# Another order of a windowed-attention transformer's software-pipelined loop on four engines, and all softmax scaling on POOL

## The edit

The order of the calls in `body` is another on PE, DVE, ACT and POOL; the assignment of stages to PSUM slots and the table `USES` go with it, and POOL runs three pairs ahead rather than four. All four `weights` of a pair are on POOL (before: two on POOL, two on DVE). On SP the shift of x2 of the pair before is issued between the two shifts of v. Some waits move: the copy of x to the shifted buffer waits for the last v matmuls of the pair before, the first k (not q) matmul waits for the layer's weights, the table of the rotary factors is waited for before the first rotary product of q and k of a tile 0, and the sums of squares wait for k at b = 0 and q at b = 1. What is computed, and every instruction's shape, is the same.

In the diff below the lines taken out of the four bodies are left out (the order before is in the listing above); a body as it stands after the change is its lines with a blank or a plus in front.

```diff
--- before.py
+++ after.py
@@ -918,8 +918,8 @@
         def shifts(p):
             shift_v(p, 0)
+            shift_x2(p - 1)
             shift_v(p, 1)
-            shift_x2(p - 1)
         def layer(l, more):
             for p in range(max(2, 2)):
@@ -1037,32 +1037,35 @@
                                op=ALU.mult).then_inc(tab_ready, hi - lo)
         def body(i):
+            if on(i + 1):
+                add(i + 1, 1, 0)
+                weights(i + 1, 0, 0)
             if on(i):
                 variance(i)
+            if on(i + 1):
+                weights(i + 1, 0, 1)
+            if on(i + 3):
+                gather(i + 3)
+            if on(i):
                 deviation(i)
+            if on(i + 2):
+                add(i + 2, 0, 1)
+            if on(i):
+                add_bias(i)
+            if on(i + 2):
+                add(i + 2, 0, 0)
             if on(i + 1):
+                table(i + 1)
+                weights(i + 1, 1, 1)
                 weights(i + 1, 1, 0)
             if on(i + 2):
+                norms(i + 2, 0, 0)
                 norms(i + 2, 0, 1)
...
                 norms(i + 2, 1, 1)
                 add(i + 2, 1, 1)
-        steps(pool, 4, body)
+                norms(i + 2, 1, 0)
+        steps(pool, 3, body)
     @block.scalar
     def _(act):
@@ -1074,7 +1077,7 @@
         def turned_x(p, at):
+            after(act, v_done, 2 * p)
             act.wait_ge(xs_edge, p + 1)
             act.wait_ge(xT_done, p + 1)
             act.activation(xsT[0:HALF, 0:2 * P], at[0:HALF, 0:2 * P], ACT.Copy)
@@ -1099,7 +1102,7 @@
         def copy_v(p, b, at):
             n = 2 * p + b
             act.wait_ge(v_done, n + 1)
-            after(act, pv_done, n - 1)
             after(act, vs_ready, 16 * VS_DMAS * n)
             act.activation(V[:, b, :, :].rearrange("p e (h d) -> p e h d", h=HP),
                            at[:, :].rearrange("p (h e d) -> p e h d", h=HP, e=2), ACT.Copy).then_inc(v_copied, 1)
@@ -1182,54 +1185,53 @@
             ins.then_inc(gl_ready, 1)
         def body(i):
+            if on(i + 1):
+                expo(i + 1, 1, 0)
+                attended(i + 1, 0, slot[1])
+            if on(i + 2):
+                square_q(i + 2, 1, slot[0])
+            if on(i):
+                x2_last(i)
+            if on(i + 2):
+                copy_v(i + 2, 0, slot[2])
+                square_k(i + 2, 1, slot[3])
+            if on(i + 1):
+                turned_p(i + 1, 1, slot[1])
+            if on(i + 2):
+                k_edge(i + 2, 0)
+            if on(i):
+                affine(i, slot[1])
+            act.preload_act_table(ACT.Gelu)
             if on(i + 3):
                 x_edge(i + 3)
...
             if on(i + 1):
+                attended(i + 1, 1, slot[0])
+            if on(i + 2):
+                turned_q(i + 2, 0, slot[1])
+            if on(i):
+                gated(i, slot[2])
             if on(i + 2):
                 turned_k(i + 2, 0, slot[0])
+            act.preload_act_table(ACT.Exp)
             if on(i + 3):
                 turned_x(i + 3, slot[3])
             if on(i + 2):
                 expo(i + 2, 0, 0)
                 expo(i + 2, 0, 1)
+                copy_v(i + 2, 1, slot[0])
                 turned_k(i + 2, 1, slot[3])
             if on(i + 3):
+                square_k(i + 3, 0, slot[2])
+            if on(i + 2):
+                k_edge(i + 2, 1)
+                turned_q(i + 2, 1, slot[0])
+                turned_p(i + 2, 0, slot[1])
             if on(i + 3):
+                square_q(i + 3, 0, slot[3])
             if on(i + 1):
                 centred(i + 1)
+            if on(i + 2):
+                expo(i + 2, 1, 1)
         steps(act, 3, body)
@@ -1251,6 +1253,8 @@
             dve.wait_ge(q_done if b == 0 and which == 0 else (sq_q, sq_k)[which], n + 1)
             if zero(p):
                 dve.wait_ge(tab_ready, BT)
+            elif b == 0 and (not isinstance(p, int) or p >= 4):
+                dve.wait_ge(tab_ready, p - 3 + BT)
             dve.tensor_tensor(out=qk[:, b, which, :].rearrange("p (h d) -> p h d", d=HD),
                               in0=at[:, :].rearrange("p (h d) -> p h d", d=HD),
@@ -1268,7 +1272,7 @@
         def sums(p, b, which):
             n = 2 * p + b
             h = slice(HEADS * which, HEADS * which + HEADS)
-            if b == 0 and which == 0:
+            if ((1, 0), (0, 1))[which][b]:
                 dve.wait_ge((sq_q, sq_k)[which], n + 1)
             dve.tensor_reduce(ss[:, b, h, 0], squares[:, which, :].rearrange("p (h d) -> p h d", d=HD),
                               AX_X, ALU.add).then_inc((ssq_sum, ssk_sum)[which], 1)
@@ -1372,80 +1376,69 @@
                               op=ALU.add).then_inc(x_new, 1)
         def body(i):
...
+            if on(i + 1):
+                totals(i + 1, 1, 1)
+                inverse(i + 1, 1, 1)
+                totals(i + 1, 1, 0)
+            if on(i + 2):
+                floor(i + 2, 0, 0)
+            if on(i + 1):
+                inverse(i + 1, 1, 0)
+            if on(i + 2):
+                sums(i + 2, 0, 1)
+                rope_cos(i + 2, 1, 0, slot[0])
+                floor(i + 2, 0, 1)
+                rope_sin(i + 2, 1, 0, slot[0])
                 sums(i + 2, 1, 1)
+                normed(i + 2, 0, 0)
+            if on(i + 1):
+                add_x(i + 1, 0, slot[2])
+            if on(i + 2):
                 floor(i + 2, 1, 1)
+                rope_cos(i + 2, 1, 1, slot[3])
+                normed(i + 2, 0, 1)
+                rope_sin(i + 2, 1, 1, slot[3])
+                sums(i + 2, 1, 0)
+            if on(i + 1):
+                add_x(i + 1, 1, slot[1])
+            if on(i + 2):
+                floor(i + 2, 1, 0)
+            if on(i + 1):
+                statistics(i + 1, 0)
+            if on(i + 2):
+                normed(i + 2, 1, 1)
+                row_max(i + 2, 0, 0, slot[2])
+                row_max(i + 2, 0, 1, slot[2])
+                less_max(i + 2, 0, 0, slot[2])
+                less_max(i + 2, 0, 1, slot[2])
+            if on(i + 1):
+                statistics(i + 1, 1)
+            if on(i):
+                product(i, slot[1])
+            if on(i + 2):
+                totals(i + 2, 0, 0)
                 normed(i + 2, 1, 0)
+                inverse(i + 2, 0, 0)
                 totals(i + 2, 0, 1)
             if on(i + 1):
+                moments(i + 1)
             if on(i + 2):
                 inverse(i + 2, 0, 1)
             if on(i + 3):
+                rope_cos(i + 3, 0, 1, slot[2])
+            if on(i):
+                residual(i, slot[1])
             if on(i + 3):
+                rope_sin(i + 3, 0, 1, slot[2])
+                rope_cos(i + 3, 0, 0, slot[3])
+                rope_sin(i + 3, 0, 0, slot[3])
+            if on(i + 2):
+                row_max(i + 2, 1, 0, slot[2])
+                row_max(i + 2, 1, 1, slot[2])
+                less_max(i + 2, 1, 0, slot[2])
+                less_max(i + 2, 1, 1, slot[2])
             if on(i + 3):
                 sums(i + 3, 0, 0)
         steps(dve, 3, body)
@@ -1453,10 +1446,10 @@
     def _(pe):
         USES = (
-            ((ropeq, 2, 2, 2), (qbd_ready, 2, 1, 2), (kT_ready, 2, 1, 2), (gl_ready, 1, 1, 0), (ropek, 2, 1, 3)),
-            ((S_read[1], 2, 2, 1), (ropek, 2, 2, 2), (S_read[1], 2, 1, 2), (x2_ready, 2, 2, 1), (qbd_ready, 2, 2, 2)),
-            ((v_copied, 2, 1, 2), (xnT_ready, 1, 1, 0), (PT_ready, 2, 2, 1), (oT_ready, 2, 2, 1), (sq_q, 2, 1, 3)),
-            ((PT_ready, 2, 1, 1), (oT_ready, 2, 1, 1), (x2_ready, 2, 1, 1), (v_copied, 2, 2, 2), (xsT_ready, 1, 1, 3), (hT_ready, 1, 1, 0), (kT_ready, 2, 2, 2), (x_new, 1, PAIRS + 1, 0)),
+            ((oT_ready, 2, 2, 1), (kT_ready, 2, 1, 2), (v_copied, 2, 2, 2), (qbd_ready, 2, 2, 2), (ropeq, 2, 2, 3)),
+            ((PT_ready, 2, 2, 1), (xnT_ready, 1, 1, 0), (qbd_ready, 2, 1, 2), (x2_ready, 2, 2, 1), (hT_ready, 1, 1, 0), (x_new, 1, PAIRS + 1, 0), (PT_ready, 2, 1, 2), (oT_ready, 2, 1, 2)),
+            ((x2_ready, 2, 1, 1), (gl_ready, 1, 1, 0), (S_read[1], 2, 1, 2), (ropek, 2, 1, 3), (S_read[1], 2, 2, 2), (v_copied, 2, 1, 3)),
+            ((ropek, 2, 2, 2), (xsT_ready, 1, 1, 3), (kT_ready, 2, 2, 2), (sq_q, 2, 1, 3)),
         )
         def free(uses, k, i):
@@ -1478,7 +1471,7 @@
         def qkv(p, b, part, h, at):
             l = p // PAIRS
-            if b == 0 and part == 0 and h == 0:
+            if b == 0 and part == 1 and h == 0:
                 pe.wait_ge(w_ready, 16 * W_PARTS * (l + 1))
                 pe.wait_ge(xsT_ready, p + 1)
@@ -1591,81 +1584,80 @@
             mm.then_inc(w2_done, 1)
         def body(i):
+            if on(i + 2):
+                qkv(i + 2, 1, 0, 1, slot[0])
+                free(USES[3], 0, i)
+                qkv(i + 2, 1, 1, 0, slot[3])
+                qkv(i + 2, 0, 2, 1, slot[2])
+                qkv(i + 2, 1, 1, 1, slot[3])
             if on(i + 1):
                 free(USES[1], 0, i)
...
```

(166 more changed lines are left out.)

66 lines of the change are left out of this document (2 added, 64 removed).

## What the kernel has to compute

```python
for i in range(6):                                  # x: [2, 1024, 128]
    x = attn_layer(shift_tokens(x), Wqkv[i], q_scale[i], k_scale[i], Wo[i]) + x
    x = ffn_layer(shift_tokens(x), ln_g[i], ln_b[i], W1[i], b1[i], W2[i], b2[i]) + x

def attn_layer(x, Wqkv, qs, ksc, Wo):               # 16 heads of 64, window 32
    q, k, v = jnp.split(x @ Wqkv, 3, -1)            # per head from here on
    q = l2norm(q) * qs
    k = l2norm(k) * ksc
    q = q * cos * scale + rotate_half(q) * sin * scale
    k = k * cos / scale + rotate_half(k) * sin / scale
    # each window of 32 queries sees its own keys and those of the window before, banded
    attn = softmax(where(mask, -big, q @ k.T * 8.0), -1)
    return (attn @ v) @ Wo

def ffn_layer(x, g, bln, W1, b1, W2, b2):
    hg = ((x - mu) / sqrt(var + 1e-05) * g + bln) @ W1 + b1
    a, gate = jnp.split(hg, 2, -1)                  # 341 each
    return a * gelu(gate) @ W2 + b2
```

## The kernel as it stood

| what | value |
|---|---|
| time, median of 3 runs | 1806.75 us (1803.77 to 1808.51) |
| the profiled execution's own time | 1806.08 us |
| its span in the trace | 1804.3 us |
| PE busy | 1677.0 us (93%) |
| DVE busy | 1592.7 us (88%) |
| POOL busy | 1325.2 us (73%) |
| ACT busy | 1240.7 us (69%) |
| mean granted TensorE clock | 0.983 |

### Its profile

How to read it: one execution, slowest core, us unless ns; L and a number is a source line. 1 busy time by engine, 2 the same in 40 slices (tenths; PEclk the granted TensorE clock), 3 DMA queues, 4 the chain that set the end, 5 groups by cost and what they waited for, 6 DMA issues and landing times. The chain is left out here.

```text
span 1804.3 us, 78858 instructions
## 1 busy us (share of the span) xinstructions
PE 1677.0 (93%) x32896; PEld 1252.0 (69%) x32896; DVE 1592.7 (88%) x2674; ACT 1240.7 (69%) x1928; POOL 1325.2 (73%) x861
## 2 busy tenths in 40 slices
PE   4878689899999999999999999999999999999985
PEld 3555456677777777777777777777777777777764
DVE  3886888899999999999999999999999999999972
ACT  2766566677677776777767777677776777767753
POOL 2311776688787887878878788787887878878760
PEclk9999999999999999999999999999999999999986
DMA  4000122222222121222222222222222222212211
GB/s 134 1 2 1 38 68 62 52 53 67 53 67 66 51 68 44 69 71 52 68 52 54 71 61 68 53 60 55 68 69 55 60 61 55 70 44 54 55 39 49
DMA packets 90313, 101.10 MB, mean 56 GB/s; under 512 B 33426, under 2 KB 48400, under 8 KB 90000
## 3 DMA queue, kind: packets, MB, share of 16 engines
q1 hardware_dynamic: 90256, 100.29, 21.8%
HBM read 20.54 MB, written 1.05 MB: 12 GB/s over the span
## 5 line engine op out<-in xcount | busy, mean ns | idle before, releaser
L983 POOL TENSOR_TENSOR rnorm<-ssm,minus_half 128x16 f32<-128x16 f32 x192 | 600.7, 3136 | 8.5 <-DVE ssm L1280 8.4
L1490 PE MATMUL slot<-wqkv,xsT 128*128 (+1 forms) x1152 | 572.2, 607 | 21.4 <-DVE x L1338 15.6
L976 POOL TENSOR_TENSOR qk<-qk,qk_sin 128x1024 f32<-128x1024 f32 x192 | 454.2, 2366 | 121.4 <-DVE qk_sin L1263 121.4
L1490 PEld LDWEIGHTS slot<-wqkv,xsT 128*128 128x128 f32 x1152 | 194.4, 192 | 135.9 <-issue 100.0
L1289 DVE TENSOR_TENSOR qk<-qk,rnorm 128x1024 f32<-128x1024 f32 x192 | 238.1, 1240 | 45.9 <-POOL rnorm L983 23.8
L1255 DVE TENSOR_TENSOR qk<-slot,rot_l 128x1024 f32<-128x1024 f32 x192 | 233.5, 1216 | 18.1 <-issue 8.6
L1263 DVE TENSOR_TENSOR qk_sin<-slot,rot_l 128x1024 f32<-128x1024 f32 x192 | 233.0, 1214 | 0.0
L1273 DVE TENSOR_REDUCE ss<-squares 128x16 f32<-128x1024 f32 x192 | 227.9, 1187 | 0.0
L1551 PEld LDWEIGHTS slot<-PT,Vw 64*64 64x64 f32 x9216 | 190.1, 136 | 48.2 <-issue 48.1
L1563 PEld LDWEIGHTS slot<-wo,oT 128*128 128x128 f32 x1536 | 188.2, 193 | 46.2 <-issue 37.2
L1029 POOL TENSOR_TENSOR probs<-probs,rtotal 128x512 f32<-128x512 f32 x96 | 100.2, 1044 | 156.3 <-DVE rtotal L1324 156.3
(11 more groups left out here) (150 smaller groups left out, 3248.9 us busy)
## 6 DMA issues: line engine op xcount, KB each, us to landing
Vw<-V SPq DMA_DIRECT2D x384, 128.0 KB, 2.4
Vw<-V SPq DMA_DIRECT2D x384, 64.0 KB, 2.0
wqkv<-in_L_ffn_Wqkv SPq DMA_DIRECT2D x30, 256.0 KB
wo<-in_L_ffn_Wo SPq DMA_DIRECT2D x24, 128.0 KB
xs<-x SPq DMA_DIRECT2D x48, 56.0 KB
w<-in_L_ffn_W SPq DMA_DIRECT2D x6, 341.0 KB, 2.9
wqkv<-in_L_ffn_Wqkv SPq DMA_DIRECT2D x1, 1536.0 KB
qk<-in_L_attn_x SPq DMA_DIRECT2D x4, 256.0 KB, 2.9
```

The lines of the kernel that those rows point to most:

```text
L976: pool.tensor_tensor(out=qk[:, b, which, :], in0=qk[:, b, which, :], in1=qk_sin[:, which, :], op=ALU.add).then_inc((uq_done, uk_done)[whic ...
L983: pool.tensor_tensor(out=rnorm[:, b, h], in0=ssm[:, b, h], in1=minus_half[:, h], op=ALU.pow).then_inc((rq_done, rk_done)[which], 1)
L1490: mm = pe.matmul(at[:, BANK * h:BANK * h + BANK], xsT[:, b * P:(b + 1) * P], w, start=True, stop=True)
```

## Expected

PE was taken to bound the loop; its v matmuls' wait, 0.34 us a pair over 48 pairs, gives 16 us, less 2 us for new waits: 1807 - 14 = 1793 us, range 1768 to 1826.

## Measured

The edit saved 2.3% of the run time.

The changed kernel takes 1766.93 us (median of 4 runs, 1757.93 to 1768.05) against 1805.26 us (4 runs) before: a ratio of 0.977, 95% interval 0.975 to 0.980.

The account below looks back on a forecast made before the run.

Parts of the forecast that it names:

- PE, 98.6% busy: Steady loop: PE, busy 907.3 of 920 us, was taken as the bound, at 32.3 us a pair.
- the wait that would go: PE's v matmuls waiting for the slot DVE's residual add reads: 9.7 us in 920, 0.34 us a pair.
- The ceiling: Most that could be won, PE's idle time: 0.45 us a pair over 48 pairs, 21 us.
- such bubbles: Short PE waits hidden under modelled ends of matmuls, said to add a little to the 21 us, unsized.
- Moving load off DVE: Two scalings a pair leave DVE, 1.4 us, for POOL, 2.1 us; said to pay only through PE's waits.
- room on all engines: DVE and POOL were both to stay under 32.3 us a pair, so neither becomes the bound by load.
- The loads: Work per pair: DVE to fall from 30.4 to 29.1 us, POOL to rise from 26.8 to 28.9.
- The strongest way to the other side: POOL's inverse norms, scaling, transposed probabilities come late; PE waits 0.5 us a pair, ending near 1820 us; slower overall 0.26.

## Afterwards

### Why the prediction was wrong: the loop before was not bound by PE

The main cause of the measured outcome, 1766.93 us after 1805.26: before, a pair of tiles took 32.27 us because closed chains of dependences through POOL, DVE, PE and ACT were that long. They held PE up at two places of each pair: the v matmuls waited 0.51 us until DVE's residual add had read their slot, and the transposes of one tile's k 0.27 us on the mean until DVE had scaled it, behind POOL's inverse norms. The new order together with the scalings on POOL makes these chains shorter than PE's own work; both waits are gone, and a pair takes the 31.56 us for which PE is busy without a pause. Over the 41 steady pairs this is 29.0 us; another 7.8 us come where the pipeline runs empty (three pairs in 70.4 us, before 78.2) and 2.6 us at the start.

What failed and what held, step by step:

- **PE, 98.6% busy, was said to bound the loop. It did not.** With its longest wait taken away alone (the residual add no longer read the slot), a pair still took 32.27 us to the hundredth, and other waits of PE grew in its place: the transposes of k, 0.27 us late before, were 0.44 us late, and the weight load for the transposes of the probabilities waited 0.7 us a pair for ACT where it had waited 0.2. Matmul ends in a trace are modelled and matmuls overlap, so a PE that waits a little before a stage looks busy. After the change PE is busy 920.0 of 920 us, and a pair stays at 31.56 us when all four scalings, 4.2 us of POOL's work, are left out. That PE alone is the bound there is read from its busy time; DVE and ACT were not relieved.
- **The gain was put at 0.34 us a pair, by the wait that would go. That wait was worth nothing by itself.** The wait did go, as said, and by the starts of the matmuls it was 0.51 us rather than 0.34. But by itself it gained nothing, since the wait for the scaled k, which the prediction didn't name, held PE at almost the same time. The two, 0.51 and 0.27 us on the mean, are 0.78 together, about the 0.71 us that the pair gained when both were gone.
- **The ceiling was put at PE's idle time, 0.45 us a pair, 21 us in all. It was too low.** PE was busy 907.3/920 x 32.27 = 31.8 us of a pair before and 31.56 after, for the same matmuls: about 0.26 us a pair of waiting had been counted as busy. The prediction named such bubbles and gave them no size. And it took all 48 pairs at one gain, while the 7 pairs at the two ends of the pipeline gained 10.4 us, 1.5 us each. The larger part, at the end, comes with the order: with half of the scalings back on DVE the last three pairs still took 69.7 us.
- **Moving load off DVE was said to pay only through PE's waits, with room on all engines. Half right.** With the two scalings left out of DVE and nothing else changed, a pair took 32.10 us, 0.17 less. In the new order the move is needed: with half of the scalings back on DVE, in the one placing that was tried, a pair took 32.17 us, so the order alone has 0.10 of the 0.71. And in the old order it is harmful: all four on POOL took 36.9 us a pair and 2015 us in all, as POOL then stood 7.6 us a pair for inverse sums and PE 2.7 us for the scaled k; the rest of that loss, 2.0 us a pair, came with a lower granted clock. Neither half of the change, as tried, is worth 0.2 us; the two together are worth 0.71.
- **The loads were sized well.** DVE was to fall to 29.1 us a pair and did (848.5/920 x 31.56 = 29.1). POOL was to rise to 28.9 us and rose to 27.8, since one of its instructions in each pair no longer takes 1 us more than the same ones beside it (see the last section).
- **The strongest way to the other side, a late POOL chain, did not come.** The chain feared was inverse norms, scaling and transposes of the probabilities, all on POOL, with 0.5 us a pair of waiting on PE. In the changed kernel the weight load waits 0.3 us a pair for the scaled probabilities, PE itself never, and without any scaling a pair takes the same 31.56 us. The risk was real: a late chain on POOL is what came when the scalings moved without the new order.

How firmly this is shown: one chain of before can be followed through its trace for 32.26 us, from a rotary product on DVE over 12.8 us of unbroken work on POOL, the scaling of k, the transposes, weighing, scores and gate matmuls on PE, the gelu on ACT and back to DVE. Its last link of POOL, one inverse norm, took 1 us longer than the others. Three repairs shorten this chain: moving the 0.72 us of POOL's work that make the rotary factors, taking 1.4 us of scaling off DVE, and moving the DVE instruction that did the stretching. They gained 0.16, 0.17 and, in its faster pairs, 0.12 us a pair, and all end between 32.10 and 32.15 us. In all three PE's wait for the scaled k all but went (0.07 us or less was left of 0.27 on the mean), while PE still waited at the v matmuls or just ahead of them: that is the second chain. What lengthens it counts one to one: in the third of these runs the pairs in which POOL lost 1.12 us took 32.93 us and those in which it lost 0.34 took 32.14, and the loss came by ACT to DVE's residual add, which the v matmuls wait for. The repair of the v matmuls' wait alone gained nothing, since the scaled k then held PE. No run takes both waits away in the old order, so that the two together make the 0.71 us is read from the traces and not shown by a run.

### What to carry to other kernels

In a software-pipelined loop whose engines are 73 to 99% busy, the wait seen on the fullest engine is not the price of anything until it is known that this engine sets the period; look for the closed chain, one iteration long, in which every instruction waits for the one before or stands behind it, and compare its length with the engine's own work. Here two chains were nearly equal, so a single repair yielded a small part of what it removed, while a joint new order reached the time for which PE is busy. Moving work to an engine with room pays only with an order that asks for its inputs when they are there: the same move gained 0.6 us a pair in one order and lost 4.7 in the other, 2.7 of them at full clock.

### What the runs showed of the hardware

A small POOL instruction was stretched when it met a DVE instruction with two SBUF operands. In the kernel before it is an inverse norm of 128x16, about once a pair: it took 3.88 us where the other three of the pair took 2.90. The same over the whole execution, before and then after (minimum, median and maximum in ns):

```profile
L983 POOL TENSOR_TENSOR rnorm<-ssm,minus_half x192: 2894/2913/3979, 187.6 to 1734.3; 128x16 f32<-128x16 f32 x192
```

```profile
L983 POOL TENSOR_TENSOR rnorm<-ssm,minus_half x192: 2894/2904/2913, 186.8 to 1706.5; 128x16 f32<-128x16 f32 x192
```

Where 1.12 us of the DVE instruction were left when POOL's began, it took 0.97 us longer (42 of the 192 before); where 0.60 us were left, 0.44 (4 of them); and where 0.21 us were left, in the run with one DVE instruction moved, 0.06. So POOL's instruction takes longer by what is left of the DVE one, less 0.15 us. After the change no POOL instruction of the loop begins under such a DVE instruction, and all 192 take 2.9 us. By the Trainium skill, page "SBUF — State Buffer", section "SBUF: two separate sides", a DVE instruction with two SBUF inputs and a POOL instruction that reads SBUF hold a shared port pair exclusively; the trace agrees in this direction. The page also has whichever starts first hold it for the whole instruction. That is not what the other direction shows here: 88 times in 920 us of the changed loop the DVE scaling of q or k began 0.07 to 0.33 us after an inverse norm of 2.90 us on POOL, and it took its usual 1.21 to 1.23 us. The measurement decides: here a long POOL instruction on 16 columns did not hold DVE up for its length.

That the stretch went is part of the shorter chain, but its share in the 0.71 us is not measured alone: moving the DVE instruction away from this place only made it meet two others. These were a product of 128x2 of 0.20 us that took 0.54, and an inverse root of 128x2 of 0.71 us that took 1.83.

TensorE's granted clock fell where PE idled more. With all four scalings on POOL in the old order PE was busy 31.9 of 34.9 us in one pair at full clock, and in 34 of 41 steady pairs the mean clock was 0.95 or 0.91, a part of the pair being at the lower of the two levels; such pairs took 36.4 to 38.0 us, those at full clock 34.9 to 35.1. In the kernel before and in the changed one, with PE busy 98.6% and 100%, it was 1.00 in all 41.
